# A slot for every head group, row loads over 48 partitions, mask rows placed once, and the zeros of the expert slots sent behind all rows

## The chip, the cores and the metric

The kernel runs on one NeuronCore of a Trainium2 chip. The metric is the device time of one execution in microseconds (us). A profiled execution also has a span, from the first to the last instruction that the hardware profiler recorded; the views of the profile count from the start of the span. The engines are TensorE (PE; its weight loads are PEld), VectorE (DVE), ScalarE (ACT), GpSimd (POOL) and SyncE (SP), which only issues transfers. DMA transfers run on 16 DMA engines; those that SyncE issues stand in a queue of their own, and those that GpSimd issues in another.

## What is computed

Two blocks, each with a token mixer and a mixture of experts, on x of shape (2, 512, 128). The change touches the first mixer, causal attention with 16 heads of 8 channels and one image key ahead of the 512 keys:

```python
qkv = x @ c_attn_w + c_attn_b                    # q, k, v of 16 heads with 8 channels
k = concat([cond @ uk_w.T + uk_b, k_word]); v = concat([cond @ uv_w.T + uv_b, v_word])
scores = where(kj <= qi + 1, q @ k.T / sqrt(8), -10000) + mask
x = x + ffn0(softmax(scores) @ v @ c_proj_w + c_proj_b)     # 8 experts, top 2
x = x + ffn1(cond1(x))                                      # 8 experts, top 2, capacity 320
```

## The kernel before

**Rows.** The attention works in bf16 on split numbers: q and k in three parts each, combined into six products, so that a head's score is one product over 6 x 8 = 48 rows (ROWS). Three more rows carry the mask (split in three, against ones in q), and three more the negative row maximum (split in three, against ones in k). The parts are made by ScalarE and VectorE (`part`), stored by SyncE into DRAM (q_rows, k_rows; `store_parts`) and loaded back in the layout that TensorE needs (`load_rows`): tile qr and tile kr, 64 partitions for each of two heads.

**Groups and slots.** The heads of a batch form four groups of four heads; with two batches that is eight groups. qr and kr have SLOTS = 4 slots; group n uses slot n % 4. One group is loaded by four transfers. In q_rows three rows of zeros stand ahead of the 48 data rows, and in k_rows three mask rows behind them, so a row load covers 51 partitions. `store_consts` writes the mask rows and the zero rows to DRAM, once per launch, and SyncE waits for them before the first row load.

**Order.** A list (`schedule`) sets the order of TensorE's work. Per group n there are the a-pieces ("score": scores by rows of queries, of which VectorE takes the maxima into mA; "maxT": the transposed maxima, copied by VectorE to mrow) and the b-pieces of group n - 2 ("s": first the image scores, L1057, then the scores by rows of keys, L1071, to which ScalarE applies exp; "pv": the values, L1096). The image scores and the "s" pieces need the group's maxima in qr: SyncE stores mrow there (`store_max`, L551), for all eight groups in turn, and `load_rows(n + 3)` of the groups from the fifth on stands in SyncE's queue between those stores. A row load into a used slot waits until the slot's last scores are done (s_done).

**GpSimd.** After it has built its constants and split the mask (L700 to L703), GpSimd clears three rows of kr (L708 to L710), waits until group 1's rows have landed, and issues four weight tiles of 512 KB (`load_weights`, w_ring, L716) and two transfers of zeros into the slots of the first experts in DRAM (x0_clear, L725). Every later weight tile waits until an older one has been converted: ScalarE makes its high part (`high_part`, L835) and VectorE its low part (L1493), at fixed places of the schedule. The fifth tile's high part stands at place 28 of the "s" pieces, in the third group (its image scores have place 22).

Of the kernel before, what the change touches and what calls it, by code (L numbers as in the profile page):

```python
# [5 lines left out]
ALU = mybir.AluOpType  # L6
# [12 lines left out]
G = 4  # L19
# [16 lines left out]
MAX_ROW = 0  # L36
DATA_ROW = 3
MASK_ROW = DATA_ROW + ROWS
SLOTS = 4
# [73 lines left out]
def build(nc, x, cond, mask, attn_w, attn_b, proj_w, proj_b, uk_w, uk_b, uv_w, uv_b,  # L113
          et, W1, b1, W2, b2, W3, b3, l1w, gate_w, c_fc, fc_b, c_proj, pr_b, out):
    ctx = ExitStack()
    with ctx:
# [7 lines left out]
        q_rows_d = dram("q_rows", (B, DATA_ROW + ROWS, H, S), BF16)  # L124
        k_rows_d = dram("k_rows", (B, ROWS + 3, H, IMG + S), BF16)
# [13 lines left out]
        with ExitStack() as pre:  # L139
# [10 lines left out]
            mres = sb("mres", [B, S], F32, pre)  # L150
            vb_bc = sb("vb_bc", [P, D], F32, pre)
# [62 lines left out]
        with ExitStack() as at:  # L214
# [5 lines left out]
            mpart = sb("mpart", [B, 3, IMG + S], BF16, at)  # L220
            zero_row = sb("zero_row", [3, S], BF16, at)
# [6 lines left out]
            rows_sb = sb("rows_sb", [P, D], F32, at)  # L228
# [57 lines left out]
        def sems(names):  # L286
# [19 lines left out]
        fill_ready, filled, trimmed, masked, wqk_ready, own_ready = sems(  # L306
            "fill_ready filled trimmed masked wqk_ready own_ready")
# [168 lines left out]
        def _(sp):  # L476
# [23 lines left out]
            def store_parts(b):  # L500

                for i in range(2):
                    n = 2 * b + i
                    rows = k_rows_d[b, 0:ROWS] if i else q_rows_d[b, DATA_ROW:DATA_ROW + ROWS]
# [41 lines left out]
            def store_max(n):  # L546

                sp.wait_ge(a_used, a_at[("maxT", n)] + 1)
                for i in range(2):
                    to = HALF * i + MAX_ROW  # L550
                    sp.dma_start(qr[to:to + 3, n % SLOTS], mrow[i:3 * G:2, n % 2, :]  # L551
                                 ).then_inc(max_in[n % SLOTS], 16)
# [76 lines left out]
        def _(pool):  # L629
            step = stepper(pool, pool_step)  # L630
            step(pool.memset(fill[:, :], 0.0))
            for i in range(2):
                pool.memset(fill[HALF * i + MAX_ROW:HALF * i + MAX_ROW + 3, 2:3], ONES2)
                last = pool.memset(fill[HALF * i + 32:HALF * i + MASK_ROW + 3, 1:2], ONES2)
            step(last)
            for i in range(2):
                last = pool.memset(fill[HALF * i + 32:HALF * i + MASK_ROW, 1:2], 0.0)
# [10 lines left out]
            pool.memset(mpart[:, :, 0:IMG], 0.0)  # L648
            pool.memset(zero_row[:, :], 0.0)
# [42 lines left out]
            for b in range(B):  # L692
                for k in range(2):
# [6 lines left out]
            step(pool.tensor_copy(mpart[:, 0, IMG:], mask_sb[:, :]))  # L700
            step(pool.tensor_tensor(mres[:, :], mask_sb[:, :], mpart[:, 0, IMG:], ALU.subtract))
            step(pool.tensor_copy(mpart[:, 1, IMG:], mres[:, :]))
            pool.tensor_tensor(mpart[:, 2, IMG:], mres[:, :], mpart[:, 1, IMG:], ALU.subtract  # L703
                               ).then_inc(mask_ready, 1)


            pool.wait_ge(filled, 2)
            pool.memset(kr[MAX_ROW:MAX_ROW + 3, :, :, 1:IMG], 0.0)  # L708
            pool.memset(kr[HALF + MAX_ROW:HALF + MAX_ROW + 3, :, :, 0:32], 0.0)
            pool.memset(kr[HALF + MAX_ROW:HALF + MAX_ROW + 3, :, :, 33:IMG], 0.0).then_inc(trimmed, 1)  # L710
# [82 lines left out]
        def _(act):  # L793
# [3 lines left out]

            act.wait_ge(fill_ready, 1)
            for t, col in ((qr, 1), (kr, 2)):
                flat = t[:, :, :, :].rearrange("p s j t -> p (s j t)").bitcast(F32)  # L800
                act.activation(flat, fill[:, 0:1].broadcast_to([P, flat.shape[1]]), ACT.Identity,
                               bias=fill[:, col:col + 1]).then_inc(filled, 1)
# [1159 lines left out]
```

## Time and profile before

| what | value |
|---|---|
| median of 3 runs | 404.05 us (403.57 to 404.99) |
| profiled execution | 404.37 us, span 402.6 us |
| busy share of the span | PE 69%, DVE 66%, ACT 46%, POOL 32% |
| 16 DMA engines | 43.56 MB, 108 GB/s in the mean |

The profiled execution's own time is the span and 1.8 us around it. The busy shares are means over stages with different limits, so the stages are read one by one. The attention lies between 40 and 168 us, the first expert block behind it up to about 308 us, the second up to the end.

### The profile page before, as it was taken

The numbers are of one execution on the slowest core, as the hardware profiler recorded it, in microseconds if no ns is written. First come the engines' busy times: TensorE is split into PE (matmuls) and PEld (weight loads), VectorE is DVE, ScalarE is ACT, GpSimd is POOL, SyncE is SP. The second block draws the span as 40 slices with busy tenths as digits, with TensorE's granted clock in tenths as the row PEclk, the third lists the DMA queues.
The fourth block names the chain that finished last, engine by engine and source line by source line (L and its number), as shares of the span: only waits on it lengthen the run. The fifth ranks groups of instructions, "written<-read, shape, count | busy, mean of one in ns | idle before, by whom it ended". The sixth has DMA issues, their size and how long they took to land.

```text
span 402.6 us, 8615 instructions
## 1 busy us (share of the span) xinstructions
PE 277.1 (69%) x3005; PEld 191.1 (47%) x3005; DVE 263.8 (66%) x689; ACT 183.3 (46%) x405; POOL 126.9 (32%) x175
## 2 busy tenths in 40 slices
PE   3760720198887889765988999999961838299900
PEld 2450410054443444344988966766641816177700
DVE  4781840078888875868798677777748587368503
ACT  6240000077777856603665544555455406066602
POOL 8600300001111111286355232222221067217760
PEclk9955555589999999975999999999995659679975
DMA  5731796105444324136158611110003011312114
GB/s 180 273 92 51 263 346 255 62 15 143 147 145 150 101 69 112 53 103 235 47 179 273 192 42 28 31 36 25 15 22 111 1 39 48 85 42 77 40 43 156
DMA packets 25479, 43.56 MB, mean 108 GB/s; under 512 B 3869, under 2 KB 16620, under 8 KB 25310
## 3 DMA queue, kind: packets, MB, share of 16 engines
q0 software_dynamic: 8336, 26.47, 20.1%
q1 hardware_dynamic: 15998, 13.85, 11.3%
q10 hardware_dynamic: 1104, 2.70, 1.8%
q8 instruction: 26, 0.43, 0.4%
q14 instruction: 15, 0.12, 0.1%
HBM read 27.30 MB, written 15.60 MB: 107 GB/s over the span
## 4 chain that ended last, share of the span: by engine, by line
PE 39%; DVE 15%; SPq 12%; DMA 12%; POOL 9%; issue 7%; ACT 4%; ACTq 1%; POOLq 0%; DVEq 0%
PE pair L1228 8%; POOL y_rows L787 6%; SPq L543 5%; DMA qr<-mrow 4%; POOL x_slots L733 4%; SPq L544 4%; PE bank L1249 4%; PE pair L1198 3%; PE bank L1096 3%; DVE w_sb L1493 2%; DMA back<-y_rows 2%; DVE mA L1555 2%; PE bank L1071 2%; DMA q_rows<-zero_row 2%; DVE mA L1561 2%
## 5 line engine op out<-in xcount | busy, mean ns | idle before, releaser
L716 POOL DMA_DIRECT2D w_ring<-in_L_ffn_W_dram x24 | 18.4, 770 | 137.5 <-DVE w_sb L1493 108.0
L861 ACT ACTIVATE p_ring<-bank 128x512 f32<-128x512 f32 x80 | 43.3, 597 | 19.7 <-PE bank L1079 19.3
L880 ACT ACTIVATE h<-pair,cols 128x128 f32<-128x128 f32 x108 | 30.6, 376 | 41.6 <-PE pair L1198 32.4
L1038 PE MATMUL pair<-kr,qr 64*128 64x128 bf16 (+3 forms) x128 | 23.1, 347 | 35.6 <-DMA kr<-k_rows 28.2
L733 POOL DMA_INDIRECT x_slots<-sent,slot x32 | 34.7, 1084 | 38.1 <-DVE slot L1815 19.2
L1555 DVE TENSOR_REDUCE mA<-pair 128x4 f32<-128x512 f32 (+1 forms) x16 | 15.3, 957 | 40.3 <-PE pair L1044 40.2
L1228 PE MATMUL pair<-w_sb,h 128*128 x180 | 41.3, 379 | 0.0
L771 POOL DMA_INDIRECT y_rows<-y_sb,id_now x19 | 21.0, 1105 | 57.2 <-DVE y_sb L1709 43.6
L1561 DVE TENSOR_REDUCE mA<-pair 128x2 f32<-128x768 f32 (+1 forms) x32 | 34.0, 1086 | 4.6 <-PE pair L1044 4.6
L1493 DVE SCALAR_TENSOR_TENSOR w_sb<-w_ring,w_sb 128x1024 f16<-128x1024 f32 x24 | 29.2, 1216 | 0.2 <-ACT w_sb L835 0.2
L855 ACT ACTIVATE pimg<-bank 128x512 f32<-128x512 f32 x8 | 4.8, 597 | 53.2 <-PE bank L1057 53.0
L880 ACT ACTIVATE h<-bank,cols 128x128 f32<-128x128 f32 x76 | 21.8, 368 | 13.6 <-PE bank L1213 6.4
L1038 PEld LDWEIGHTS pair<-kr,qr 64*128 64x128 bf16 x128 | 7.6, 104 | 40.5 <-issue 29.9
L1228 PEld LDWEIGHTS pair<-w_sb,h 128*128 128x128 f16 x180 | 17.6, 98 | 17.8
L835 ACT ACTIVATE w_sb<-w_ring 128x1024 f16<-128x1024 f32 x24 | 25.3, 1061 | 1.5 <-DMA w_ring<-in_L_ffn_W_dram 0.8
L1071 PE MATMUL bank<-qr,kr 64*128 64x512 bf16 (+3 forms) x128 | 21.9, 310 | 1.0 <-ACT pimg L855 0.3
L1249 PE MATMUL bank<-w_sb,h 128*128 (+1 forms) x276 | 19.8, 219 | 3.1 <-DVE h L1698 2.9
L1096 PE MATMUL bank<-p_ring,v_sb 128*9 128x512 f32 (+3 forms) x256 | 21.7, 434 | 0.2 <-ACT p_ring L861 0.2
L1044 PE MATMUL pair<-causal_a,turned 64*128 64x128 bf16 x256 | 20.7, 247 | 0.0
L1354 PE MATMUL bank<-w_sb,hT 128*128 128x128 f16 (+1 forms) x288 | 19.1, 224 | 2.0 <-DVE hT L1866 2.0
L1198 PE MATMUL pair<-xgT,w_sb 128*128 128x128 f16 x276 | 20.1, 223 | 0.0
L1354 PEld LDWEIGHTS bank<-w_sb,hT 128*128 128x128 f16 (+1 forms) x288 | 17.6, 104 | 3.9 <-DVE hT L1866 2.5
(312 smaller groups left out, 646.0 us busy)
## 6 DMA issues: line engine op xcount, KB each, us to landing
w_ring<-in_L_ffn_W_dram POOLq DMA_DIRECT2D x24, 512.0 KB, 5.9
x_slots<-w_sb POOLq DMA_DIRECT2D x2, 2064.0 KB, 19.4
fc_sb<-in_L_ffn_c_fc_dram POOLq DMA_DIRECT2D x4, 512.0 KB, 5.6
cp_sb<-in_L_ffn_c_proj_dram POOLq DMA_DIRECT2D x4, 512.0 KB, 6.8
back<-y_rows SPq DMA_DIRECT2D x8, 256.0 KB, 3.3
kr<-k_rows SPq DMA_DIRECT2D x16, 114.8 KB
qr<-q_rows SPq DMA_DIRECT2D x16, 102.0 KB
x_slots<-w_sb ACTq DMA_DIRECT2D x1, 1290.0 KB, 6.8
```

Source lines behind the costliest of these rows:

```text
L733: pool.indirect_dma_start(dst, bass.IndirectOffsetOnAxis(ap=slots[:, k, b, r:r + 1], axis=0), row.bitcast(F16) if dst is x0_d else row, No ...
L861: act.activation(p_ring[:, w % P_RING, 0:width], bank(4 + v % 3)[:, 0:width], ACT.Exp).then_inc(exp_done, 1)
L880: ins = act.activation(to[:, c * P:(c + 1) * P], got[:, c * P:(c + 1) * P], ACT.Gelu, bias=cols[:, bass.ds(e * HC + (bias_row + c), 1)], s ...
L1038: mm(to[:, i, at:at + n_keys], qr[rows, n % SLOTS, pr, t * P:(t + 1) * P], kr[rows, n % SLOTS, pr, IMG:IMG + n_keys], start=True, stop=Fal ...
L1071: mm(bank(4 + (v + i) % 3)[:, at:at + S - kc * P], kr[rows, n % SLOTS, j // 2, IMG + kc * P:IMG + (kc + 1) * P], qr[rows, n % SLOTS, j // ...
L1096: ins = mm(bank(7)[32 * j:32 * j + HD + 1, kc * P:], v_sb[:, b, kc, g * G + j, :], p_ring[:, p_index(n, k) % P_RING, at:at + S - kc * P], ...
L1198: ins = mm(bank(1 + s)[:, m * P:(m + 1) * P], w1_all[wq][:, bass.ds(e * HID + m * P, P)], xgT[:, s, xq, :], start=(n == 0), stop=(n == len ...
L1228: ins = mm(bank(3), h1[:, s, hq, k * P:(k + 1) * P], w2_all[wq][:, bass.ds(e * (HC * HID) + k * HID, HID)], start=(k == 0 and n == 0), sto ...
L1249: ins = mm(bank(5)[:, 0:D], h2[:, s, hq, k * P:(k + 1) * P], w3_sb[k][wq][:, bass.ds(e * P, P)], start=(k == 0 and n == 0), stop=(k == HC ...
L1354: ins = mm(bank(4 + e % 2)[0:k, t * P:t * P + D], hT[:, e % 2, hq, c, t * P:t * P + k], cp16[wq][:, e, c * D:(c + 1) * D], start=(c == 0 a ...
L1493: dve.scalar_tensor_tensor(out=lo, in0=w_ring[n % W_RING][:, :], scalar=W_UP, in1=hi, op0=ALU.mult, op1=ALU.subtract).then_inc(w_lo, 1)
L1561: dve.tensor_reduce(mA[:, b, t, at_head:at_head + 2], got[:, :, 0:n_keys], AX_X, ALU.max).then_inc(a_used, 1)
```

## The change

- SLOTS becomes eight: every group has a slot of its own, the modulo and the wait on s_done fall away. The fills of qr and kr by ScalarE are made per batch, four slots each; those of the second batch stand behind ScalarE's two transfers of zeros.
- The rows are laid out anew: 48 data rows, then three mask rows, then three rows of maxima. The mask rows and the zero rows leave q_rows and k_rows; a row load covers 48 partitions. TensorE's scores go over 51 rows (USED = 54 with the maxima) where they went over 64.
- The split mask is stored once (mask_d) and placed into all four slots of a batch by two GpSimd transfers (`place_mask`); TensorE waits for them (masked). `store_consts` goes, and with it SyncE's waits for it.
- GpSimd's clearing of kr (`trim`) is made per batch and over 32 partitions.
- SyncE's order becomes: parts of batch 0, rows 0 and 1, parts of batch 1, rows 2 and 3, and then in turn rows 4, maxima 0, rows 5, maxima 1, rows 6, maxima 2, rows 7, maxima 3 to 7.
- GpSimd waits for group 2's rows (before: group 1's) before the first four weight tiles, and for group 7's rows before the zeros of the expert slots; the other weight tiles stand behind them.

```diff
-MAX_ROW = 0
-DATA_ROW = 3
-MASK_ROW = DATA_ROW + ROWS
-SLOTS = 4
+MASK_ROW = ROWS
+MAX_ROW = MASK_ROW + 3
+USED = MAX_ROW + 3
+SLOTS = B * NG
...
-        q_rows_d = dram("q_rows", (B, DATA_ROW + ROWS, H, S), BF16)
-        k_rows_d = dram("k_rows", (B, ROWS + 3, H, IMG + S), BF16)
+        q_rows_d = dram("q_rows", (B, ROWS, H, S), BF16)
+        k_rows_d = dram("k_rows", (B, ROWS, H, IMG + S), BF16)
+        mask_d = dram("mask_parts", (B, 3, S), BF16)
...
-            def store_consts():
-
-                for m in range(3):
-                    sp.dma_start(k_rows_d[:, ROWS + m].rearrange("b h t -> b h t"),
-                                 mpart[:, m:m + 1, :].broadcast_to([B, H, IMG + S])).then_inc(masked, 16)
-                for b in range(B):
-                    sp.dma_start(q_rows_d[b, 0:DATA_ROW],
-                                 zero_row[:, :].rearrange("p (o t) -> p o t", o=1).broadcast_to([3, H, S])
-                                 ).then_inc(masked, 16)
-
...
                 b, g = divmod(n, NG)
-                if n >= SLOTS:
-                    sp.wait_ge(s_done, s_index(n - SLOTS + 1, 0))
                 for i in range(2):
                     heads = slice(g * G + i, (g + 1) * G, 2)
-                    q_to = slice(HALF * i, HALF * i + DATA_ROW + ROWS)
-                    k_to = slice(HALF * i + DATA_ROW, HALF * i + DATA_ROW + ROWS + 3)
-                    sp.dma_start(qr[q_to, n % SLOTS], q_rows_d[b, :, heads, :]).then_inc(qk_in[n % SLOTS], 16)
-                    sp.dma_start(kr[k_to, n % SLOTS], k_rows_d[b, :, heads, :]).then_inc(qk_in[n % SLOTS], 16)
+                    to = slice(HALF * i, HALF * i + ROWS)
+                    sp.dma_start(qr[to, n], q_rows_d[b, :, heads, :]).then_inc(qk_in[n], 16)
+                    sp.dma_start(kr[to, n], k_rows_d[b, :, heads, :]).then_inc(qk_in[n], 16)
...
             store_parts(0)
-            sp.wait_ge(mask_ready, 1)
-            store_consts()
             sp.wait_ge(filled, 2)
             sp.wait_ge(trimmed, 1)
-            sp.wait_ge(masked, 16 * (3 + B))
             rows_stored(0)
             load_rows(0)
             load_rows(1)
...
             load_rows(2)
             load_rows(3)
             rows_stored(1)
-            for n in range(groups):
+            sp.wait_ge(trimmed, 2)
+            for n in range(NG, groups):
+                load_rows(n)
+                store_max(n - NG)
+            for n in range(groups - NG, groups):
                 store_max(n)
-                if 0 < n and n + SLOTS - 1 < groups:
-                    load_rows(n + SLOTS - 1)
...
+            def place_mask(b):
+
+                for i in range(2):
+                    rows = slice(HALF * i + MASK_ROW, HALF * i + MASK_ROW + 3)
+                    pool.dma_start(kr[rows, b * NG:(b + 1) * NG, :, IMG:].rearrange("p s j t -> p (s j) t"),
+                                   mask_d[b].rearrange("m (o t) -> m o t", o=1).broadcast_to([3, NG * PAIRS, S])
+                                   ).then_inc(masked[b], 16)
+
+            def trim(b):
+
+                mine = slice(b * NG, (b + 1) * NG)
+                pool.memset(kr[32:HALF, mine, :, 1:IMG], 0.0)
+                pool.memset(kr[HALF + 32:P, mine, :, 0:32], 0.0)
+                pool.memset(kr[HALF + 32:P, mine, :, 33:IMG], 0.0).then_inc(trimmed, 1)
+
+            pool.wait_ge(mask_ready, 1)
+            pool.dma_start(mask_d.rearrange("b m t -> b m t"), mpart[:, :, :]).then_inc(mask_stored, 16)
             pool.wait_ge(filled, 2)
...
+            trim(0)
+            pool.wait_ge(mask_stored, 16)
+            place_mask(0)
+            pool.wait_ge(filled, 4)
+            trim(1)
+            place_mask(1)
...
-            pool.wait_ge(qk_in[1], 64)
+            pool.wait_ge(qk_in[2], 64)
             for n in range(W_RING):
                 load_weights(n)
+            pool.wait_ge(qk_in[groups - 1], 64)
             x0_clear = x0_d.rearrange("(h p n w) c -> h p n (w c)", h=2, p=P, w=CLEAR_RUN)
...
+            def fill_slots(t, col, b):
+
+                flat = t[:, b * NG:(b + 1) * NG].rearrange("p s j t -> p (s j t)").bitcast(F32)
+                act.activation(flat, fill[:, 0:1].broadcast_to([P, flat.shape[1]]), ACT.Identity,
+                               bias=fill[:, col:col + 1]).then_inc(filled, 1)
+
             act.wait_ge(fill_ready, 1)
             for t, col in ((qr, 1), (kr, 2)):
...
+                fill_slots(t, col, 0)
...
+            fill_slots(qr, 1, 1)
+            fill_slots(kr, 2, 1)
...
-                pe.wait_ge(qk_in[n % SLOTS], 64 * (n // SLOTS + 1))
+                pe.wait_ge(qk_in[n], 64)
+                pe.wait_ge(masked[b], 32)
```

## Rows read from the trace of the kernel before

**Rows 1.** A stretch: us; PE, PEld, DVE, ACT, POOL busy; clock; DMA share; GB/s.

```profile
53.40:73.40 20.00, 0.45 (x8) 0.21 (x6) 1.80 (x2) 0.00 (x0) 0.00 (x0) 0.50 0.71 270
```

**Rows 2.** The chain of waits, 0 to 80 us: start, us, what.

```profile
24.88 6.68 DMA q_rows<-zero_row
...
50.68 7.50 SPq L543
...
73.71 5.95 DMA qr<-mrow
```

**Rows 3.** TensorE in order of time: start, us, what [idle before it, what ended it].

```profile
40.41 0.29 PE L1038 MATMUL pair<-kr,qr 64*128 64x128 bf16 x2 [8.67 <-DMA kr<-k_rows]
...
73.36 0.29 PE L1038 MATMUL pair<-kr,qr 64*128 64x128 bf16 x2 [19.55 <-DMA kr<-k_rows]
...
79.71 0.64 PE L1057 MATMUL bank<-qr,kr 128*64 128x512 bf16 x2 [5.53 <-DMA qr<-mrow]
...
101.23 0.41 PE L1057 MATMUL bank<-qr,kr 128*64 128x512 bf16 x2 [0.56 <-DMA qr<-mrow]
...
123.16 0.41 PE L1057 MATMUL bank<-qr,kr 128*64 128x512 bf16 x2 [0.80 <-DMA qr<-mrow]
```

**Rows 4.** ScalarE in order of time, 0 to 13 us.

```profile
6.07 2.21 ACT L801 ACTIVATE kr<-fill 128x2304 f32<-128x2304 f32 x1
...
8.30 0.41 ACT L809 COPY rows_own<-rows_sb 3x128 f32<-3x128 f32 x1
12.26 0.62 ACT L825 CAST part<-q 128x512 bf16<-128x512 f32 x1 [3.54 <-DVE q L1400]
```

**Rows 5.** VectorE in order of time, 15 to 96 us.

```profile
15.04 1.58 DVE L1412 TENSOR_TENSOR res<-q,part 128x512 f32<-128x512 f32 x1
...
31.79 0.42 DVE L1480 COPY wcT_sb<-pair 128x256 f32<-128x256 f32 x1 [0.58 <-PE pair L1020]
...
51.08 0.40 DVE L1572 COPY mrow<-pair 12x512 bf16<-12x512 bf16 x1
51.98 3.22 DVE L1561 TENSOR_REDUCE mA<-pair 128x2 f32<-128x768 f32 x3 [0.49 <-PE pair L1044]
...
94.98 0.40 DVE L1572 COPY mrow<-pair 12x512 bf16<-12x512 bf16 x1
```

**Rows 6.** GpSimd in order of time, the last of its memsets of kr.

```profile
16.82 0.34 POOL L710 MEMSET kr<- 3x248 bf16 x1
```

**Rows 7.** SyncE's issues: in order of time; all of line 543 (min/median/max ns).

```profile
18.40 2.38 SPq L511 DMA_DIRECT2D k_rows<-part  x3
...
95.41 1.47 SPq L551 DMA_DIRECT2D qr<-mrow  x2
...
L543 SPq DMA_DIRECT2D qr<-q_rows x16: 246/380/7495, 31.7 to 121.4; - x16
```

**Rows 8.** Transfers: KB each, median us to landing; for the weight tiles, all three.

```profile
x_slots<-w_sb POOLq DMA_DIRECT2D x2, 2064.0 KB, 19.4
...
tg<-x_slots SPq DMA_DIRECT2D x6, 129.0 KB, 2.3
...
DMA to landing us min/median/max: 3.7/5.9/10.9
```

**Rows 9.** Three stretches: part stores, zeros, row loads (columns as in rows 1).

```profile
42.50:45.50 3.00, 2.16 (x20) 0.73 (x18) 2.98 (x4) 0.00 (x0) 0.00 (x0) 0.50 0.84 287
57.00:65.00 8.00, 0.00 (x0) 0.00 (x0) 0.00 (x0) 0.00 (x0) 0.00 (x0) 0.50 1.03 413
74.00:78.00 4.00, 0.18 (x4) 0.00 (x0) 0.86 (x3) 0.00 (x0) 0.00 (x0) 0.50 0.20 72
```

**Rows 10.** ScalarE in order of time; the last row from the chain.

```profile
105.83 1.05 ACT L835 ACTIVATE w_sb<-w_ring 128x1024 f16<-128x1024 f32 x1
106.77 1.56 ACT L861 ACTIVATE p_ring<-bank 128x512 f32<-128x512 f32 x3
...
109.53 0.22 PE bank L1071 x2
```

More of the change, by code:

```diff
@@ L150, in build @@
             mres = sb("mres", [B, S], F32, pre)
+            rows_sb = sb("rows_sb", [P, D], F32, pre)
+            mpart = sb("mpart", [B, 3, S], BF16, pre)
             vb_bc = sb("vb_bc", [P, D], F32, pre)
@@ L305, in build @@
         rows_out = [sem(f"rows_out{n}") for n in range(2 * B)]
-        fill_ready, filled, trimmed, masked, wqk_ready, own_ready = sems(
-            "fill_ready filled trimmed masked wqk_ready own_ready")
+        masked = [sem(f"masked{b}") for b in range(B)]
+        fill_ready, filled, trimmed, mask_stored, wqk_ready, own_ready = sems(
+            "fill_ready filled trimmed mask_stored wqk_ready own_ready")
         a_done, a_used, m_parts, s_done, exp_done, pv_done, o_ready, cnt_ready, slot_ready, tab_ready = sems(
@@ L503, in store_parts @@
                     n = 2 * b + i
-                    rows = k_rows_d[b, 0:ROWS] if i else q_rows_d[b, DATA_ROW:DATA_ROW + ROWS]
+                    rows = k_rows_d[b] if i else q_rows_d[b]
                     rows = rows.rearrange("(c d) h t -> (d h) c t", d=HD)
@@ L550, in store_max @@
                     to = HALF * i + MAX_ROW
[L551 to L552 removed]
+                    sp.dma_start(qr[to:to + 3, n], mrow[i:3 * G:2, n % 2, :]).then_inc(max_in[n], 16)
             store_parts(0)
[L555 to L556 removed]
             sp.wait_ge(filled, 2)
             sp.wait_ge(trimmed, 1)
[L559 removed]
             rows_stored(0)
@@ L632, in _ @@
             for i in range(2):
-                pool.memset(fill[HALF * i + MAX_ROW:HALF * i + MAX_ROW + 3, 2:3], ONES2)
-                last = pool.memset(fill[HALF * i + 32:HALF * i + MASK_ROW + 3, 1:2], ONES2)
+                pool.memset(fill[HALF * i + 32:HALF * i + MASK_ROW + 3, 1:2], ONES2)
+                last = pool.memset(fill[HALF * i + 32:HALF * i + MAX_ROW + 3, 2:3], ONES2)
             step(last)
             for i in range(2):
-                last = pool.memset(fill[HALF * i + 32:HALF * i + MASK_ROW, 1:2], 0.0)
+                pool.memset(fill[HALF * i + 32:HALF * i + MASK_ROW, 1:2], 0.0)
+                last = pool.memset(fill[HALF * i + 32:HALF * i + MAX_ROW, 2:3], 0.0)
             last.then_inc(fill_ready, 1)
@@ L699, in _ @@
             pool.wait_ge(mask_in, 16)
[L700 to L704, printed above, removed]
-            pool.wait_ge(filled, 2)
-            pool.memset(kr[MAX_ROW:MAX_ROW + 3, :, :, 1:IMG], 0.0)
-            pool.memset(kr[HALF + MAX_ROW:HALF + MAX_ROW + 3, :, :, 0:32], 0.0)
-            pool.memset(kr[HALF + MAX_ROW:HALF + MAX_ROW + 3, :, :, 33:IMG], 0.0).then_inc(trimmed, 1)
+            step(pool.tensor_copy(mpart[:, 0, :], mask_sb[:, :]))
+            step(pool.tensor_tensor(mres[:, :], mask_sb[:, :], mpart[:, 0, :], ALU.subtract))
+            step(pool.tensor_copy(mpart[:, 1, :], mres[:, :]))
+            pool.tensor_tensor(mpart[:, 2, :], mres[:, :], mpart[:, 1, :], ALU.subtract).then_inc(mask_ready, 1)
+            def place_mask(b):
[11 more added lines that the diff above has]
+            pool.dma_start(mask_d.rearrange("b m t -> b m t"), mpart[:, :, :]).then_inc(mask_stored, 16)
+            pool.wait_ge(filled, 2)
+            trim(0)
[4 more added lines that the diff above has]
+            place_mask(1)
             def load_weights(n):
@@ L1036, in score @@
                     for i in range(2):
-                        rows = slice(HALF * i, HALF * (i + 1))
-                        mm(to[:, i, at:at + n_keys], qr[rows, n % SLOTS, pr, t * P:(t + 1) * P],
-                           kr[rows, n % SLOTS, pr, IMG:IMG + n_keys], start=True, stop=False,
+                        rows = slice(HALF * i, HALF * i + MAX_ROW)
+                        mm(to[:, i, at:at + n_keys], qr[rows, n, pr, t * P:(t + 1) * P],
+                           kr[rows, n, pr, IMG:IMG + n_keys], start=True, stop=False,
                            tile_position=(HALF * i, 0), skip_group_check=True)
@@ L1053, in image_scores @@
                     pe.wait_ge(exp_done, v - 2)
-                pe.wait_ge(max_in[n % SLOTS], 32 * (n // SLOTS + 1))
+                pe.wait_ge(max_in[n], 32)
                 to = bank(4 + v % 3)
                 for pr in range(PAIRS):
-                    ins = mm(to[HALF * pr:HALF * (pr + 1), :], kr[:, n % SLOTS, pr, 0:IMG], qr[:, n % SLOTS, pr, :],
+                    ins = mm(to[HALF * pr:HALF * (pr + 1), :], kr[:, n, pr, 0:IMG], qr[:, n, pr, :],
                              start=True, stop=True, tile_position=(0, HALF * pr))
@@ L1067, in second_scores @@
                         j, kc, at = units[i][at_span]
-                        rows = slice(HALF * i, HALF * (i + 1))
+                        rows = slice(HALF * i, HALF * i + USED)
                         if at_span == 0 and v + i >= 3:
@@ L1071, in second_scores @@
                         mm(bank(4 + (v + i) % 3)[:, at:at + S - kc * P],
-                           kr[rows, n % SLOTS, j // 2, IMG + kc * P:IMG + (kc + 1) * P],
-                           qr[rows, n % SLOTS, j // 2, kc * P:], start=True, stop=False,
+                           kr[rows, n, j // 2, IMG + kc * P:IMG + (kc + 1) * P],
+                           qr[rows, n, j // 2, kc * P:], start=True, stop=False,
                            tile_position=(HALF * i, 0), skip_group_check=True)
@@ L1570, in _ @@
                     if n >= 2:
-                        dve.wait_ge(max_in[(n - 2) % SLOTS], 32 * ((n - 2) // SLOTS + 1))
+                        dve.wait_ge(max_in[n - 2], 32)
                     copy(mrow[:, n % 2, :], flat.bitcast(BF16)[0:3 * G, 0:S]).then_inc(a_used, 1)
```

8 lines of the change are left out of this document (removed).

## The prediction, made before the changed kernel ran

> **What bounds the kernel now.** I read the page first, for its slices: TensorE's row is nearly empty between 53 and 79 us. Three views say why. In the stretch from 53.4 to 73.4 us [rows 1] TensorE and VectorE work 0.45 and 1.80 of 20 us while the DMA engines are 0.71 busy. The chain of waits [rows 2] names what runs: SyncE first waits 6.68 us for the zero rows; later its queue sits in the issues of row loads (one takes 7.50 us), and the first store of the maxima comes behind them. TensorE's rows [rows 3] show the holes that this leaves: 8.67 us before the first score, 19.55 us before the third group's first score, 5.53 us before the first image scores, which need the stored maxima. From 79.71 us on the attention runs evenly: only the image scores of every second group still wait (0.56 us at 101.23, 0.80 at 123.16: 1.4 in all). Two groups take 101.23 - 79.71 - 0.56 = 21.0 us, the next two 123.16 - 101.23 - 0.80 = 21.1. TensorE was granted half its clock (1.2 GHz) in the empty stretch [rows 1]; the two groups behind it pay nothing visible for that, beside the two that follow.
>
> The sum is made against the profiled execution, 404.37 us (span 402.6); the median of the runs, 404.05, lies 0.1% below it. About 0.3% is what a measurement of this kernel can tell from no change.
>
> **The start.** The fills of qr and kr are as long as before (four slots each), and two more fill the other four: 2.2 us for kr as its fill now, and for qr, with eight ninths of the columns, 2.0 [rows 4]. They stand behind rows_own, which ends at 8.7 us, and run to 12.9 or 13.0; ScalarE idles 3.54 us there until the first cast at 12.26. The cast comes 0.7 us late and ends at 13.5; VectorE's residue, which reads it, starts at 15.04 [rows 5]. Cost 0, with 1.5 us to spare; without that cover up to 4.2 us. The two memsets added to and the two taken from GpSimd's start, and the trims (the last takes 0.34 us [rows 6]) lie under the same projection stage: 0.
>
> SyncE no longer sends mask rows and zero rows. The last store of parts is issued by 18.40 + 2.38 = 20.8 us [rows 7], lands some 2.3 us later (a 129 KB load takes 2.3 from issue to landing [rows 8]), and the row loads of groups 0 and 1 go out at 23 instead of 24.88 + 6.68 = 31.6. GpSimd has the mask split before 16.82 [rows 6], then stores it, waits, and places it. Neither DMA is in the trace; bounded by 2.3 and 3.7 us [rows 8] for each landing and 0.7 for each of three issues, batch 0's mask is there by 23 to 26 us. What is late next is VectorE's copy of wcT, whose end at 31.79 + 0.42 = 32.2 us [rows 5] TensorE awaits anyway. So the first score starts at 32.25 instead of 40.41: 8.2 us gained.
>
> **Row loads.** While nothing but row loads moves (74 to 78 us), the DMA share is 0.20, that is 3.2 of 16 engines, at 72 GB/s; the stores of 128 partitions reach 0.84 and 287 GB/s [rows 9]. 51 rows fall into three equal shares and no more up to 16; 48 fall into 16, as 128 do. A group's four loads move 2 x 48 x 2 x (512 + 576) x 2 bytes = 418 kB: 5.8 us at 72 GB/s, 1.5 us at 287. The 51-row loads are nearest in size, the 128-partition stores in how they divide; I take 1.5, since 3.2 engines is what the share shows, and keep 5.8 for a rival. On SyncE's queue four issues take 4 x 0.38 us at the median [rows 7]. The Trainium skill (DMA: Bandwidth & Descriptors, section on why a DMA increments its semaphore by 16) says that a copy runs on the largest number of engines up to 16 that divides the slowest dimension on both sides: 3 for 51, 16 for 48. By it the sum stays as below; by the 51-row loads' rate it is the third rival's.
>
> Batch 1's last part is made before the wcT copy at 31.79, in VectorE's order; stored (2.3 us to landing) and loaded again (1.5 of issues, 2.3), groups 2 and 3 are there by 39 at the latest. SyncE's new wait for the second trim, behind which all later loads and maxima stand, is met by 28, as GpSimd only has the placing of the mask ahead of it. The four weight tiles wait for group 2, the expert slots' zeros for group 7, so neither competes. Scoring of groups 0 and 1 then runs through: before, from 40.41 to the release of the next bank after the second of VectorE's last three reductions, 51.98 + 2/3 x 3.22 = 54.1 us [rows 5]; now 32.25 to 46.0. One score piece (0.7 us) later the first image scores can start, at 46.7. Their maxima, copied at 51.08 + 0.40 - 8.2 = 43.3, need two issues (1.5 us [rows 7]) and a landing and are there by 46. So image scores start at 46.7 instead of 79.71: **33.0 us gained**. The later waits for maxima, 1.4 us, go too, since no slow row loads stand ahead in the queue: **1.4**.
>
> Matmuls over 48 to 54 rows instead of 64: two image scores over all 128 rows take 0.41 us at 101.23 for 512 columns each [rows 3], a column per cycle of 2.4 GHz; the columns set the time, so fewer rows are worth nothing. The slots' waits for s_done cost SyncE's queue alone: 0.
>
> **Where the zeros go.** GpSimd now waits for group 7's rows before it issues the two transfers of zeros, and the fifth weight tile stands behind them in its queue. SyncE loads group 7 only after storing the third group's maxima. These are copied at 94.98 + 0.40, 15.7 us after the first image scores [rows 5]: now at 62.4. Two issues (1.5), three more ahead of the fourth row load (1.1) [rows 7], 2.3 to landing: 67.3. Until then GpSimd's queue holds the zeros, every tile from the fifth on and, far later, the dispatch. The zeros are 2 x 2064 KB = 4.23 MB; at the 413 GB/s of 57 to 65 us [rows 9], when almost only they moved, they take 10.2 us. The fifth tile follows: 3.7 us is the shortest from issue to landing [rows 8], so it lands at 67.3 + 10.2 + 3.7 = 81.2. ScalarE needs it 105.83 - 79.71 - 0.56 = 25.6 us after the first image scores [rows 10]: at 72.3. It stalls 8.9 us, and behind it in its order stand the exponentials. TensorE can work ahead a little: with the tile there, ScalarE casts (1.05) and makes two exponentials (1.0), and TensorE goes on at 83.3; undisturbed it would have been there at 109.53 - 79.71 - 0.56 = 29.3 after 46.7, at 76.0. **Lost: 7.3 us.** At least 0 (the tile is served first), at most 12.8 (below). The next tiles are queued close behind. From there all stages keep their distances, and the experts' dispatch needs the zeros only after the attention.
>
> Sum: 404.37 - 33.0 - 1.4 + 7.3 = **377.3 us**.
>
> One sentence rests on no row, as the trace has only weights ahead of zeros: the Trainium skill (the same page, section on two DMAs through the same engine) says that within one queue of one engine descriptors start in order. By it the tile waits and the sum is 377.3; without such an order it is the first rival's.
>
> **The rivals.** *No stall:* the tile overtakes the zeros or shares the engines with them, and lands by 72.3. For it: the tile has nothing to do with the zeros. Against: both are GpSimd's queue, and the four tiles issued before the zeros had landed before them. Then 404.37 - 34.4 = 370.0 us. *A longer stall:* zeros and weights run at the 270 GB/s of the whole stretch from 53.4 to 73.4 [rows 1], 15.7 us instead of 10.2: 382.8 us; a clock that falls in the hole and stays low would add in the same direction. Against: that mean holds the tail on the few engines that also had row loads, which are over by then. *The loads don't spread:* 5.8 us a group. Five groups and batch 1's part stores (1.6 MB by the shape of part, 5.7 us at 287 GB/s) stand ahead of the first maxima: 23 + 29 + 5.7 + 2.3 = 60 instead of 46.7, 13.4 us; group 7 lands 4 later: some 395 us. Still faster, as no zeros are in between. *Slower than before:* the wait of GpSimd for group 7 holds back the weights so long that all is given back. If the zeros drain at 72 GB/s, as what goes through three engines does, they take 58.7 us and the sum is 425.8; it turns slower when they take over 10.2 + 27 = 37 us, under 113 GB/s. Against: 413 GB/s [rows 9].
>
> **The numbers.** The forecast 0.5 (372 to 380 by itself), no stall 0.17, a longer stall 0.19, no spread 0.08, slower 0.04, and 0.02 for no difference. The range reaches to the first two rivals, with 2 us below the one and 6 above the other for both of its parts together: 368 to 389; it leaves out the last three, 0.14. Faster 0.94, same 0.02, slower 0.04.
>
> **What would show it.** First score at 32 us; row loads with a DMA share far above 0.20, each group landed 2 to 3 us after its issue; first image scores at 46 to 48; TensorE without the 19.55 us hole; zeros moving from 68 to 78 us; ScalarE waiting about 9 us for a weight tile, the fifth, near 72. I am wrong if the first score waits for a mask or a row, if image scores start after 50, or if that wait of ScalarE is absent or over 15 us.

## The result, and the profile after

The changed kernel takes 384.35 us (median of 4 runs, 382.43 to 386.69), the kernel before 404.52 in the same comparison (403.57 to 406.29): ratio 0.950, 95% interval 0.944 to 0.956. Forecast were 377.3 us and the range 368 to 389. The profiled execution of after is the longest of its four runs: 386.69 us, span 384.9.

TensorE of after, in order of time: start, us, what, and in brackets the idle time before it with what ended it. The rows are the first score, the image scores of groups 0, 2, 3 and 4, and the matmul behind the one large hole.

```profile
32.61 0.29 PE L1050 MATMUL pair<-kr,qr 51*128 51x128 bf16 x2 [0.67 <-issue]
...
47.63 0.64 PE L1069 MATMUL bank<-qr,kr 128*64 128x512 bf16 x2 [0.49 <-DMA qr<-mrow]
...
68.62 0.41 PE L1069 MATMUL bank<-qr,kr 128*64 128x512 bf16 x2
...
86.95 0.88 PE L1083 MATMUL bank<-qr,kr 54*128 54x256 bf16 x2 [9.99 <-ACT p_ring L872]
...
91.61 0.64 PE L1069 MATMUL bank<-qr,kr 128*64 128x512 bf16 x2
...
102.79 0.41 PE L1069 MATMUL bank<-qr,kr 128*64 128x512 bf16 x2
```

Read it against [rows 3]. The first score comes 40.41 - 32.61 = 7.8 us earlier, the first image scores 79.71 - 47.63 = 32.1, those of group 2 101.23 - 68.62 = 32.6: the start gave almost all that was forecast. Group 4's come only 123.16 - 102.79 = 20.4 us earlier. So 12.2 us were given back between 68.62 and 102.79, and with the wait of 0.80 us that group 4 no longer has, 13.0. The medians differ by 20.2, so by them nothing more is gained or lost behind group 4. The two profiled executions differ by 404.37 - 386.69 = 17.7 us only. What is missing lies behind the last image scores (156.79 before, 136.52 after): from there to the end of the span before takes 245.8 us and after 248.4. Over the eleven profiles here that part takes from 243.5 to 248.4 us, so a few us there can't be put down to an edit.

Where the 13.0 us were given back stands in four more views of after. ScalarE in order of time, with the cast of one weight tile:

```profile
85.35 1.06 ACT L846 ACTIVATE w_sb<-w_ring 128x1024 f16<-128x1024 f32 x1 [12.01 <-DMA w_ring<-in_L_ffn_W_dram]
```

GpSimd in order of time: the first four weight tiles, the zeros, and the next tiles.

```profile
36.94 2.94 POOL L720 DMA_DIRECT2D w_ring<-in_L_ffn_W_dram  x4 [15.57 <-DMA kr<-k_rows]
69.28 1.48 POOL L730 DMA_DIRECT2D x_slots<-w_sb  x2 [29.40 <-DMA kr<-k_rows]
70.58 2.33 POOL L720 DMA_DIRECT2D w_ring<-in_L_ffn_W_dram  x3
```

The chain of waits between 43 and 86 us: start, us, what.

```profile
44.65 2.93 DMA qr<-mrow
...
66.31 2.67 DMA kr<-k_rows
69.28 1.31 POOL x_slots L730 x2
70.58 14.74 DMA w_ring<-in_L_ffn_W_dram
```

Stretches of after, with the columns of [rows 1]: the even work ahead of the hole, the hole with the first work behind it, the work behind it alone, and the groups that follow.

```profile
52.00:79.35 27.35, 22.37 (x313) 10.77 (x310) 21.34 (x32) 16.93 (x29) 4.37 (x6) 1.00 0.44 157
79.35:93.00 13.65, 5.96 (x56) 3.00 (x58) 3.31 (x5) 5.14 (x8) 0.72 (x1) 0.50 0.75 255
86.95:93.00 6.05, 5.95 (x56) 2.99 (x58) 2.79 (x5) 3.54 (x6) 0.72 (x1) 0.50 0.44 151
93.00:120.00 27.00, 23.09 (x347) 11.97 (x342) 23.35 (x37) 21.50 (x38) 3.61 (x5) 1.00 0.26 86
```

The chain reads as one sentence. The last row load lands, GpSimd issues the zeros, the fifth weight tile stands behind them for 14.74 us, ScalarE idles 12.01 us for it and TensorE 9.99 us for ScalarE's exponentials. In the hole the granted clock falls from 1.00 to 0.50 (1.2 GHz), and it stays there for the first 6.05 us of work behind the hole.

### The profile page after: what moved, and what is told of

Same layout as the page of the kernel before. It is cut to its first block, busy times and chain, and to the rows that moved or that the text cites. A ratio compares the mean times of both kernels' runs of the same rounds, so it can differ in the third digit from the quotient of the medians.

```text
span 384.9 us, 8622 instructions
## 1 busy us (share of the span) xinstructions
PE 284.2 (74%) x3005; PEld 193.8 (50%) x3005; DVE 263.4 (68%) x689; ACT 187.4 (49%) x407; POOL 130.0 (34%) x183
## 4 chain that ended last, share of the span: by engine, by line
PE 44%; DVE 19%; DMA 11%; POOL 10%; issue 8%; ACT 5%; SPq 1%; ACTq 1%; POOLq 0%; DVEq 0%
PE pair L1240 9%; POOL y_rows L792 6%; POOL x_slots L738 4%; DMA w_ring<-in_L_ffn_W_dram 4%; PE bank L1261 4%; PE bank L1108 3%; PE pair L1210 3%; DVE mA L1573 3%; PE bank L1083 2%; DVE w_sb L1505 2%; PE pair L1050 2%; DVE mA L1567 2%; PE bank L1104 2%; PE bank L1250 2%; DMA back<-y_rows 2%
## 5 line engine op out<-in xcount | busy, mean ns | idle before, releaser
L1505 DVE SCALAR_TENSOR_TENSOR w_sb<-w_ring,w_sb 128x1024 f16<-128x1024 f32 x24 | 29.2, 1216 | 10.4 <-ACT w_sb L846 10.4
L1083 PE MATMUL bank<-qr,kr 54*128 54x512 bf16 (+3 forms) x128 | 23.3, 324 | 10.9 <-ACT p_ring L872 10.2
L1050 PE MATMUL pair<-kr,qr 51*128 51x128 bf16 (+3 forms) x128 | 23.9, 356 | 8.0 <-DVE mA L1573 6.5
L1108 PE MATMUL bank<-p_ring,v_sb 128*9 128x512 f32 (+3 forms) x256 | 22.6, 449 | 0.2 <-ACT p_ring L872 0.2
L1261 PE MATMUL bank<-w_sb,h 128*128 (+1 forms) x276 | 20.2, 223 | 3.1 <-DVE h L1710 3.1
L1567 DVE TENSOR_REDUCE mA<-pair 128x4 f32<-128x512 f32 (+1 forms) x16 | 15.3, 956 | 8.5 <-PE pair L1056 8.4
L1210 PEld LDWEIGHTS pair<-xgT,w_sb 128*128 (+1 forms) x276 | 17.0, 98 | 6.3 <-issue 2.9
L1083 PEld LDWEIGHTS bank<-qr,kr 54*128 54x128 bf16 x128 | 7.8, 97 | 23.1 <-ACT p_ring L872 15.9
## 6 DMA issues: line engine op xcount, KB each, us to landing
x_slots<-w_sb POOLq DMA_DIRECT2D x2, 2064.0 KB, 10.4
```

The costliest lines, as they stand in the source:

```text
L1050: mm(to[:, i, at:at + n_keys], qr[rows, n, pr, t * P:(t + 1) * P], kr[rows, n, pr, IMG:IMG + n_keys], start=True, stop=False, tile_positio ...
L1083: mm(bank(4 + (v + i) % 3)[:, at:at + S - kc * P], kr[rows, n, j // 2, IMG + kc * P:IMG + (kc + 1) * P], qr[rows, n, j // 2, kc * P:], sta ...
L1108: ins = mm(bank(7)[32 * j:32 * j + HD + 1, kc * P:], v_sb[:, b, kc, g * G + j, :], p_ring[:, p_index(n, k) % P_RING, at:at + S - kc * P], ...
L1210: ins = mm(bank(1 + s)[:, m * P:(m + 1) * P], w1_all[wq][:, bass.ds(e * HID + m * P, P)], xgT[:, s, xq, :], start=(n == 0), stop=(n == len ...
L1261: ins = mm(bank(5)[:, 0:D], h2[:, s, hq, k * P:(k + 1) * P], w3_sb[k][wq][:, bass.ds(e * P, P)], start=(k == 0 and n == 0), stop=(k == HC ...
L1505: dve.scalar_tensor_tensor(out=lo, in0=w_ring[n % W_RING][:, :], scalar=W_UP, in1=hi, op0=ALU.mult, op1=ALU.subtract).then_inc(w_lo, 1)
```

## The experiments

Each kernel is the changed kernel with the edit shown, where nothing else is said. The table holds the time (median of its runs), the ratio to runs of the kernel before on the same chip with its 95% interval, the start of the first image scores, and the hole of TensorE behind a late weight tile, in us.

| run | what differs | time | ratio | image scores | hole |
|---|---|---|---|---|---|
| before | | 404.52 | 1 | 79.71 | none |
| after | | 384.35 | 0.950 [0.944, 0.956] | 47.63 | 9.99 |
| e1 | three tiles ahead of GpSimd's wait | 373.50 | 0.924 [0.915, 0.934] | 46.09 | none |
| e2 | no wait, zeros where they were | 373.43 | 0.927 [0.920, 0.935] | 48.90 | none |
| e4 | row loads of 51 partitions | 412.63 | 1.021 [1.011, 1.030] | 69.65 | 14.59 |
| e5 | same wait, tiles ahead of zeros | 373.48 | 0.925 [0.918, 0.932] | 47.07 | none |
| e6 | zeros sent twice | 390.90 | 0.970 [0.963, 0.978] | 46.09 | 20.66 |
| e7 | kernel before, zeros late | 397.32 | 0.984 [0.977, 0.991] | 69.26 | none |
| e8 | zeros in eight pieces | 369.36 | 0.913 [0.907, 0.919] | 46.95 | none |
| e9 | e8, loads in four-slot order | 369.79 | 0.916 [0.910, 0.921] | 46.14 | none |
| e10 | after once more | 384.16 | 0.950 [0.943, 0.957] | 47.18 | 10.01 |

There is no time for e3: its second pair of zeros writes the same slots as the first, with nothing that orders the two. e6 asks the same question with a spare tensor.

### Is it the tile behind the zeros? (e1, e5, e6, e10)

**e1**, the next three tiles ahead of the wait:

```
+            for n in range(W_RING + 3):
-            for n in range(W_RING):
                 load_weights(n)
             pool.wait_ge(qk_in[groups - 1], 64)
...
-            for n in range(W_RING, by_count[0]):
+            for n in range(W_RING + 3, by_count[0]):
```

> The changed kernel with weight tiles 5 to 7 issued ahead of GpSimd's wait for group 7's rows, so that the zeros stand behind them. Theory (the fifth tile stands behind the zeros in GpSimd's queue): ScalarE's 12.0 us wait for the tile goes, TensorE's 10.0 us hole and the half clock after it go with it (10.1 + 2.9 us), 371 us (368 to 374). Rival (the zeros slow the attention wherever they run, through the shared DMA engines): within 3 us of the changed kernel's 384.

Measured: 373.50 us. No cast of ScalarE waits for a tile; TensorE, in order of time, has one small wait in the hole's place:

```profile
79.71 0.41 PE L1069 MATMUL bank<-qr,kr 128*64 128x512 bf16 x2 [2.01 <-DMA qr<-mrow]
```

That is the wait of 2.01 us for maxima that SyncE sends while the zeros drain; it explains most of the 2.5 us above the value expected. It is taken up in e8.

**e5** keeps the wait and its place and only turns the order of tiles and zeros round:

```
             pool.wait_ge(qk_in[groups - 1], 64)
+            for n in range(W_RING, W_RING + 3):
+                load_weights(n)
             x0_clear = ...
...
-            for n in range(W_RING, by_count[0]):
+            for n in range(W_RING + 3, by_count[0]):
```

> The changed kernel with one thing different: behind the wait for the last group's rows, three more weight tiles are issued first and the zeros behind them, so the wait, its place and everything issued stay the same, only the order of tiles and zeros in GpSimd's queue is turned round. Theory (the hole is made by the tile standing behind 4.2 MB of zeros in one queue): the tile is issued about 68 us, lands about 72 to 73, ScalarE waits under 1.5 us for it, the hole of 10 us in TensorE and the half clock behind it are gone, and some 2 us may return as a wait for maxima that are sent while the zeros drain: 373.5 us (371 to 377). Rival (the zeros and the tiles slow each other down through the shared engines whatever the order, or GpSimd's wait for the last group is what makes the tile late): the tile lands at 78 us or later, the hole stays above 5 us, and the time is 380 to 385 us.

Measured: 373.48 us, as the theory has it. GpSimd in order of time, then the cast of the fifth tile, which waits for nothing:

```profile
68.68 2.17 POOL L720 DMA_DIRECT2D w_ring<-in_L_ffn_W_dram  x3 [28.73 <-DMA kr<-k_rows]
70.85 1.52 POOL L732 DMA_DIRECT2D x_slots<-w_sb  x2
```

```profile
72.69 1.05 ACT L848 ACTIVATE w_sb<-w_ring 128x1024 f16<-128x1024 f32 x1
```

The tile is issued at 68.68, hardly earlier than in after (70.58), and is there at 72.69 instead of 85.3. The zeros run right behind it and don't delay it; as in e1 the maxima sent meanwhile are late, and TensorE waits 1.59 us for them. So neither the lateness of GpSimd's wait nor sharing of the engines makes the hole, only the place in the queue. The Trainium skill (DMA: Bandwidth & Descriptors, section on two DMAs through the same engine) says that descriptors of one queue start in order within an engine; this pair of traces agrees, 14.74 us from issue to landing behind the zeros against at most 4.01 ahead of them.

**e6** sends the zeros a second time, to a spare tensor of the same size, ahead of the fifth tile:

```
+            spare = spare_d.rearrange("(h p n w) c -> h p n (w c)", h=2, p=P, w=CLEAR_RUN)
+            for h in range(2):
+                pool.dma_start(spare[h], zeros[:, 0:run]...).then_inc(zero0_out, 16)
```

> The changed kernel with the zeros sent twice: the same two transfers once more, right behind the first, to a spare tensor of the same size, in the same queue and ahead of the fifth weight tile; what waits for the zeros waits for all four transfers. Theory (the hole is the bytes of the zeros ahead of the tile): the tile lands about 10.2 us later, at 95 to 96, the hole grows from 10 to about 20 us, and the time is 384.4 + 10.2 = 394.6 us (391 to 399). Rival (the tile is late because GpSimd issues it late, behind its wait for the rows, and the zeros run beside it): only two more issues, 1.5 us, are added, 384 to 387 us.

Measured: 390.90 us, 0.1 below the theory's range and 4 above the rival's. The hole is what the theory said. ScalarE and TensorE, in order of time:

```profile
94.46 1.06 ACT L851 ACTIVATE w_sb<-w_ring 128x1024 f16<-128x1024 f32 x1 [22.68 <-DMA w_ring<-in_L_ffn_W_dram]
```

```profile
96.06 0.88 PE L1088 MATMUL bank<-qr,kr 54*128 54x256 bf16 x2 [20.66 <-ACT p_ring L877]
```

ScalarE's wait grows by 10.7 us and TensorE's hole by 10.7, for 4.23 MB more in the queue. Only 6.5 us of it arrive in the medians. Part of the rest is the start, which was 47.63 - 46.09 = 1.5 us earlier in this profile. Another 0.7 us is the half clock, which lasts for less work here: from the hole's end to group 4's image scores e6 takes 111.20 - 96.06 = 15.1 us, after 15.8. So the last image scores come 144.93 - 136.52 = 8.4 us later than in after; the 1.9 us between that and the medians would lie behind the attention, in the part that varies by a few us, and were not traced further.

**e10** is the changed kernel again.

> The changed kernel once more, unchanged, on the chip and in the call of the run beside it, so that the profiled hole can be read a second time. Theory: the hole of about 10 us between 76 and 87 us and the half clock behind it return, 382 to 387 us. Rival (one of the two was chance of the first profile): the hole is under 8 us or the clock stays full behind it, 378 to 381 us.

Measured: 384.16 us, hole 10.01 us, and the stretch from 79.35 to 93 us at a granted clock of 0.51:

```profile
86.73 0.88 PE L1083 MATMUL bank<-qr,kr 54*128 54x256 bf16 x2 [10.01 <-ACT p_ring L872]
```

Hole and half clock belong to the kernel, not to one profile.

### What opens the start? (e2, e4, e7)

**e2** takes out GpSimd's wait for group 7, so that the zeros leave at 39.05, straight behind the first four tiles, among row loads and maxima:

```
-            pool.wait_ge(qk_in[groups - 1], 64)
```

> The changed kernel without GpSimd's wait for group 7's rows: the zeros go out straight behind the first four weight tiles, at about 40 us, as before the change, and the later tiles follow them in time. Theory (the start is owed to loads over 16 engines, so that zeros beside them cost little; the loss is the fifth tile's place): first image scores at 48 to 51, no wait of ScalarE for a tile, 371 to 375 us. Rival (the start is owed to sending the zeros behind all rows): row loads and maxima late again, first image scores at 58 or later, 385 us or more.

Measured: 373.43 us. TensorE in order of time at its first image scores:

```profile
48.90 0.64 PE L1068 MATMUL bank<-qr,kr 128*64 128x512 bf16 x2 [2.73 <-DMA qr<-mrow]
```

With the zeros ahead of later rows TensorE waits 2.73 us for maxima, and its image scores start 1.3 us later than in after; the start is otherwise the same. Once the loads run on all engines, sending the zeros behind all rows is not what opens it, and it costs 11 us.

**e4** gives each row load three more partitions (51, the last three zeros), with mask and maxima rows moved up by three. ScalarE sends the zero rows to DRAM, ahead of its second fills:

```
+LOADED = ROWS + 3
-MASK_ROW = ROWS
+MASK_ROW = LOADED
...
-                    to = slice(HALF * i, HALF * i + ROWS)
+                    to = slice(HALF * i, HALF * i + LOADED)
...
+            for t, width in ((q_rows_d, S), (k_rows_d, IMG + S)):
+                for b in range(B):
+                    act.dma_start(t[b, ROWS:LOADED].rearrange("m h t -> h m t"),
                                   ...
```

> The changed kernel with row loads over 51 partitions: three rows of zeros stand behind the 48 data rows in DRAM and in the slots, the mask and the maxima come behind them. All else is as in the changed kernel. Theory: the loads run at a DMA share of 0.20 and some 72 GB/s, 6 us a group; the first image scores start near 60 instead of 47.6 us, and group 7's rows and the zeros come some 16 us later; 396 us (392 to 402). Rival (only the zeros' collision made the loads late, and six us a group are hidden under the scoring): first image scores within 3 us of 47.6, 384 to 388 us.

Measured: 412.63 us, 2.1% slower than before (1.1 to 3.0%) and 17 us above what was expected. Stretches of e4 in the columns of [rows 1], the first with weight tiles beside row loads, the second with row loads and maxima alone; then SyncE's issues, one of them 6.04 us long while the tiles move; then TensorE, the first row being its first score:

```profile
54.00:62.00 8.00, 0.00 (x0) 0.00 (x0) 0.00 (x0) 0.00 (x0) 0.00 (x0) 0.50 0.74 226
62.00:68.00 6.00, 0.00 (x0) 0.00 (x0) 0.00 (x0) 0.00 (x0) 0.00 (x0) 0.50 0.20 73
```

```profile
52.68 6.04 SPq L532 DMA_DIRECT2D qr<-q_rows  x1
...
61.45 3.22 SPq L540 DMA_DIRECT2D qr<-mrow  x2
```

```profile
34.46 0.29 PE L1057 MATMUL pair<-kr,qr 54*128 54x128 bf16 x2 [0.67 <-DVE wcT_sb L1499]
...
69.65 0.64 PE L1076 MATMUL bank<-qr,kr 128*64 128x512 bf16 x2 [18.28 <-DMA qr<-mrow]
...
114.17 0.88 PE L1090 MATMUL bank<-qr,kr 57*128 57x256 bf16 x2 [14.59 <-ACT p_ring L879]
```

With 51 partitions a stretch of row loads has a DMA share of 0.20 and 73 GB/s, the same as in [rows 9]; the four weight tiles then meet the loads as the zeros did before, and the maxima stand behind them. The time is 412.63 - 384.35 = 28.3 us above the changed kernel's. Up to 1.9 us of that are owed to sending the zero rows: ScalarE's four issues for them put off its first cast from 12.76 to 17.34 us, and the first score comes at 34.46 instead of 32.61. The other 26 us, still more than the whole change gains, are the price of three partitions more. The Trainium skill (DMA: Bandwidth & Descriptors, section on why a DMA increments its semaphore by 16) gives a copy the largest number of engines up to 16 that divides the slowest dimension on both sides, so 3 for 51; the share of 0.20 (3.2 of 16) agrees.

**e7** is the kernel before with the zeros moved behind the weight tile with n = 12, the thirteenth (the expectation calls it the twelfth):

```
...
             for n in range(W_RING, by_count[0]):
                 load_weights(n)
+                if n == 12:
+                    clear_x0()
```

> The kernel before with one thing different: the zeros for the expert slots are issued behind the twelfth weight tile, far from every row load; four slots, 51-partition row loads and all else as before. Theory (half of the late start was row loads colliding with zeros on their three engines, the other half the three engines themselves): the first image scores come at 64 to 70 us instead of 79.7, 388 to 393 us. Rival (three engines are the limit whether or not zeros are on them): the first image scores stay at 77 us or later and the time is 402 to 405 us.

Measured: 397.32 us. The image scores start at 69.26, where the theory had them, but the time lies 4 us above its range. The start gains 79.71 - 69.26 = 10.5 us; the profiled executions (393.95 against 404.37) differ by 10.4, the medians of that comparison (397.32 and 405.02) by 7.7. What took the other 2.8 us in the unprofiled runs was not isolated. TensorE in order of time:

```profile
40.33 0.29 PE L1042 MATMUL pair<-kr,qr 64*128 64x128 bf16 x2 [8.60 <-DMA kr<-k_rows]
...
63.03 0.29 PE L1042 MATMUL pair<-kr,qr 64*128 64x128 bf16 x2 [9.30 <-DMA kr<-k_rows]
...
69.26 0.64 PE L1061 MATMUL bank<-qr,kr 128*64 128x512 bf16 x2 [5.40 <-DMA qr<-mrow]
```

Without the zeros beside the loads the hole of 19.55 us [rows 3] shrinks to 9.30 us; that much stays with three engines and the weight tiles, which are issued from 46.59 on and still meet the loads. Next to e7, e4 is plain: both start the image scores near 69.5, and e4 lies 412.63 - 397.32 = 15.3 us above, with a hole of 14.59 us that e7 doesn't have.

The first score is another matter than the image scores. In e4 its rows come over 51 partitions too, and it doesn't wait for them, but for wcT, at 34.46. In e7, where SyncE still sends the mask and zero rows to DRAM and waits for them, it starts at 40.33, after 8.60 us of waiting for its rows. So nearly all of the 7.8 us at the first score come from dropping SyncE's mask and zero rows; the 48 partitions pay from there to the image scores.

### Can the rest be had? (e8, e9)

**e8** cuts the zeros into eight pieces of 516 KB and puts one behind each weight tile from the eighth to the fifteenth:

```
...
+            def clear_piece(m):
+                ...
+                pool.dma_start(x0_clear[m // 4, :, m % 4], zeros[:, 0:run]).then_inc(zero0_out, 16)
...
+                if n == 7:
+                    pool.wait_ge(qk_in[groups - 1], 64)
                 load_weights(n)
+                if 7 <= n < 15:
+                    clear_piece(n - 7)
```

> The changed kernel with the zeros cut into eight transfers of 516 KB, one behind each of the weight tiles from the eighth to the fifteenth, and the wait for the last group's rows ahead of the eighth tile. Theory (a hole or a wait for maxima comes only from a long run of zeros ahead of a small transfer): no piece drains for more than about 1.5 us, ScalarE finds its tiles there, the wait of 2.0 us for maxima behind the whole zeros is gone too, and the time is 2 us under that of the version with the tiles ahead of whole zeros: 371 us (368 to 374). Rival (that wait of 2.0 us is given back later, or the pieces delay tiles over a longer stretch): 373 to 377 us.

Measured: 369.36 us, 4% under the changed kernel and the fastest here beside e9. Stretches of e8 in the columns of [rows 1], and TensorE in order of time from where the hole was:

```profile
79.35:93.00 13.65, 12.04 (x184) 6.22 (x180) 11.81 (x21) 10.90 (x20) 2.54 (x4) 1.00 0.72 224
```

```profile
76.19 0.28 PE L1085 MATMUL bank<-qr,kr 54*128 54x256 bf16 x2
...
78.50 0.41 PE L1071 MATMUL bank<-qr,kr 128*64 128x512 bf16 x2
...
89.07 0.41 PE L1071 MATMUL bank<-qr,kr 128*64 128x512 bf16 x2
```

Neither the hole nor the wait for maxima is left. These are the same matmuls as those of after at 86.95, 91.61 and 102.79, so the two rows price the half clock: from the first to the second e8 takes 2.31 us at a clock of 1.00, after 4.66 at 0.50; from the first to the third 12.88 against 15.84. **The half clock behind the hole costs 3.0 us**, and with the hole of 9.99 it is the 13.0 given back.

**e9** is e8 with the loads of groups 4 to 7 held back as four slots would hold them, and without GpSimd's wait for the last group's rows, which come later now:

```
-            for n in range(NG, groups):
-                load_rows(n)
-                store_max(n - NG)
-            for n in range(groups - NG, groups):
+            for n in range(groups):
                 store_max(n)
+                if 0 < n and n + 3 < groups:
+                    sp.wait_ge(s_done, s_index(n, 0))
+                    load_rows(n + 3)
```

> The version with the zeros cut into eight pieces, and the row loads of groups 4 to 7 held back as if there were only four slots: each is issued behind the maxima and the first image scores of the group that would have had its slot, in the order of the kernel before. The loads themselves stay as they are, 48 partitions each. Theory (a slot for each group is worth nothing in time by itself, the 48 partitions are): a load of 108 KB lands in 3 us and is wanted 8 us or more after its issue, so no wait appears: 369.4 us (367 to 373). Rival (loading the last four groups early is part of the gain): TensorE waits for rows at groups 4 to 7, 375 us or more.

Measured: 369.79 us. SyncE issues group 4's loads at 54.90 instead of 35.31 to 37.16 in e8, and no matmul waits for rows:

```profile
54.90 0.32 SPq L531 DMA_DIRECT2D qr<-q_rows  x1
```

As far as the order of loads goes, a slot for each group is worth nothing in time. That mask rows can be sent once per batch, which the slots allow, was not tried apart.

## Why the prediction was right, and where not

**The start: right in mechanism, 0.9 us off.** Forecast 33.0 us, measured 32.1. The second fills lie where they were put and delay the first cast less than allowed (12.76 instead of 12.9 to 13.0). ScalarE in order of time:

```profile
8.75 2.00 ACT L806 ACTIVATE qr<-fill 128x2048 f32<-128x2048 f32 x1
10.65 2.20 ACT L806 ACTIVATE kr<-fill 128x2304 f32<-128x2304 f32 x1
12.76 0.60 ACT L836 CAST part<-q 128x512 bf16<-128x512 f32 x1
```

The first score waits for neither mask nor rows: 32.61 for 32.25. Row loads go out at 24.11 for 23. From 24 to 27 us, when nothing but them moves, the DMA share is 0.48, with 133 GB/s, where 51 partitions had 0.20 and 72 [rows 9]; the columns are those of [rows 1]:

```profile
24.00:27.00 3.00, 2.13 (x10) 2.13 (x11) 2.32 (x5) 1.19 (x2) 0.00 (x0) 0.50 0.48 133
```

They land within 3 us of their issue, by the page's transfers (KB each, median us to landing; the zeros are the first row):

```profile
x_slots<-w_sb POOLq DMA_DIRECT2D x2, 2064.0 KB, 10.4
...
kr<-k_rows SPq DMA_DIRECT2D x16, 108.0 KB, 2.9
qr<-q_rows SPq DMA_DIRECT2D x16, 96.0 KB, 2.7
```

The first image scores come at 47.63 for 46.7; 0.49 of that is a wait for maxima, which land 2.93 us after their issue instead of 2.3.

**The later waits for maxima:** forecast 1.4; both are gone, 0.56 and 0.80 us.

**Fewer rows:** forecast as worth nothing. One group takes 89.07 - 78.50 = 10.57 us in e8, half of the 21.1 that two took before.

**What failed is the size of the term "Lost: 7.3 us".** The mechanism is the one forecast, and e5 and e6 show it; it measured 9.99 us and brought a second loss of 3.0 that had been costed at nothing. The steps of the first:

- Zeros issued at 69.28, forecast 67.3. The image scores were 0.9 late, the three issues ahead of the last row load took 1.4 us instead of 1.1, and it landed 2.67 us after its issue instead of 2.3; GpSimd started 0.3 later.
- Tile landed at 70.58 + 14.74 = 85.3, forecast 81.2. Beside those 2.0 us, GpSimd took 1.31 to issue the zeros before it came to the tile, which the sum left out; 10.2 for the drain and 3.7 for the tile held within 1 us.
- ScalarE was ready for it at 85.35 - 12.01 = 73.3, forecast 72.3, so its wait was 12.0 and not 8.9.
- TensorE could work ahead as forecast, and the hole is 2 us shorter than ScalarE's wait (forecast 1.6).

The half clock was rated by [rows 1] and [rows 3] as costing nothing, because the first groups of the kernel before ran no slower behind their hole than the two that followed. In after the same fall costs 3.0 us in the groups behind the hole.

With the measured terms the sum is 404.37 - 32.1 - 1.4 + 10.0 + 3.0 = 383.9 us, against 384.35. The likeliest case's own range, 372 to 380, doesn't hold it, and the rival with the longer stall, 382.8, came nearer by number: not by the slow drain that its figure stands on, though, since the zeros landed 10.4 us after their issue and not after 15.7. What it added without a price, a clock that falls in the hole and stays low, did come. That the time still lies within 368 to 389 is luck in part: it lies where the range had been stretched for a slow drain and a falling clock together, and only the clock came.

**The rivals.** "No stall" was the right price for a kernel that has none: 370.0 forecast, 369.36 in e8. "The loads don't spread" was priced wrongly. It put the image scores at 60 and the time at some 395, "still faster, as no zeros are in between"; e4 has 69.65 and 412.63. The weight tiles took the zeros' place in the collision. For the hole its sum held 7.3 us and the 4 by which group 7 is late, 11.3, where e4 has 14.59. For the half clock behind it the sum held nothing, and e4 loses 2.9 us there (15.77 us from the hole's end to group 4's image scores, e8 12.88). So the loss had a likelier way in than the rival given for it: not slow zeros (they took 10 us), but a row load over three engines.

## What to carry to other kernels

When a large transfer moves to where nothing competes with it, look at what is queued behind it on the same queue and when that is wanted: here 4.23 MB ahead of a 512 KB tile cost 13 us, and turning the two round, or cutting the 4.23 MB into pieces of the size of a tile, brought 11 and 15 back. Before an elaborate reordering of transfers, see whether each one uses all engines: 48 partitions instead of 51 were worth some 26 us, more than the whole change gained. A hole is to be priced with the clock behind it, by the same instructions in two traces at the two clocks.

## What the runs showed of the hardware

- The granted clock of after fell to 0.50 at 79.35 us, with TensorE idle in the hole, and came back at 93.0, with TensorE at work again. In e5 and e8, without the hole, it is 1.00 there. In e6, whose hole is 10.7 us longer, it is 0.50 from 80.0 to 100.5, and 4.4 us of that stretch are work, where after has 6.0. Two stretches of e6, columns as in [rows 1]:

```profile
75.50:80.00 4.50, 0.00 (x0) 0.00 (x0) 0.00 (x0) 0.00 (x0) 0.00 (x0) 1.00 1.02 404
80.00:100.50 20.50, 4.35 (x46) 2.35 (x46) 2.45 (x2) 4.55 (x7) 0.73 (x1) 0.50 0.90 335
```

- Large transfers delay small ones on another queue too, though less. In after the first maxima, 6 KB, land 2.93 us after their issue; in e1 those issued from 72.42 on, while GpSimd's zeros drain, take 6.39 and release TensorE at 79.71. In pieces behind the tiles the same zeros cause no such wait (e8). The chain of waits of e1:

```profile
73.18 6.39 DMA qr<-mrow
```
